# Cross-attention kernel: projections spread over the groups of a batch, oT copied by ScalarE, K stack of 64 rows, old Q form for batches 1 to 3

### What does this kernel compute?

```python
q = heads(x @ W_q)
k_t, v_t = heads(text @ W_k), heads(text @ W_v)
probs_t = softmax(q @ k_t.T * 8 ** -0.5)
text_out = probs_t @ v_t
k_ip, v_ip = heads(ip @ W_k_ip), heads(ip @ W_v_ip)
sem = l2norm(probs_t @ text) @ l2norm(ip).T
probs_ip = softmax(q @ k_ip.T * 8 ** -0.5 + 0.5 * sem) * spatial_mask
out = (text_out + probs_ip @ v_ip) @ W_out + b_out + x
```

### What was edited?

- The block of projections is cut up: K for batch b + 2 at the end of window b (with V up to batch 3), G in group 1 with the turn of K, V at the end of group 2. The context loads wait for V too.
- The oT copy goes from VectorE to ScalarE; the sum `attn_out` moves from group 3 to the end of group 2 on VectorE; the output projection now follows the group's main products.
- `k_stack` has 64 rows and five slots instead of 128 and three: two copies by ScalarE, in group 2 instead of 1, and four transfers a batch instead of eight.
- Batches 1 to 3 take the older form of Q (was: batch 1 alone), and the work for the pair of batches 2 and 3 in the pairwise form falls away. The preparation of `wq4` moves from ahead of window 0 into it.

```diff
-        k_stack = sb("k_stack", [128, KT, TOK])
+        k_stack = sb("k_stack", [64, G, TOK])
...
+        OLD = 4
+
         def halves(w, g):
 
-            if w in (0, 1):
-                return [(w + 1, g - 2 + w)] if g in (2 - w, 3 - w) else []
+            if w == 0:
+                return []
+            if w == 1:
+                return [(2, g // 2)] if g in (0, 2) else []
             m, x = (w + 4) // 2, w % 2
             return [(m, x)] if g == 0 and m < B // 2 else []
...
# sync queue
-                if has(w, ahead=1) and w != 0:
-
-                    wait(sp, s_q_store[n], 16 * (i + p))
-                    wait(sp, s_ctx_mm, b + 2)
+                if w + 2 < OLD:
+                    wait(sp, s_q_mm, b + 1)
+                    sp.dma_start(xT_sb[p][:, :, :], xT[b + 2]).then_inc(s_xT_in[p], 16)
+                if has(w, ahead=1) and w + 1 >= OLD:
+
+                    wait(sp, s_q_store[n], 16 * (i + p - 1))
+                    wait(sp, s_scores, G * b)
                     sp.dma_start(q_stack[n][:, :, :].bitcast(F32),
                                  q_d[b + 1].rearrange("g r s -> r g s")).then_inc(s_q_load[n], 16)
...
-                    for odd in range(2):
...
-                        for j in range(HG):
-                            lo = 64 * odd + 16 * j
-                            sp.dma_start(k_diag[n][32 * j:32 * j + 32, j, KT * odd:KT + (G - KT) * odd, :].bitcast(F32),
-                                         k_stack[lo:lo + 16, 0:KT - odd, :].unsqueeze(1).broadcast_to(
-                                             [16, 2, KT - odd, TOK])).then_inc((s_kd_even, s_kd_odd)[odd][n], 16)
+                    for j in range(HG):
+                        sp.dma_start(k_diag[n][32 * j:32 * j + 32, j, :, :].bitcast(F32),
+                                     k_stack[16 * j:16 * j + 16, :, :].unsqueeze(1).broadcast_to(
+                                         [16, 2, G, TOK])).then_inc(s_kd[n], 16)
...
# scalar
+            def g_staged(c, cols):
+
+                wait(act, s_ctx_mm, c + 1)
+                wait(act, s_grep[c % 2], 16 * (c // 2))
+                act.activation(g_stage[c % 2][:, NIP:NIP + TOK], pa[:, cols:cols + TOK], ACT.Copy)
+                act.activation(g_stage[c % 2][:, 0:NIP], pa[:, cols + T:cols + TOK], ACT.Copy).then_inc(s_gstage, 1)
...
             def k_stacked(b, p, i):
 
                 wait(act, s_kT, b + 2)
-                wait(act, s_kd_even[p], 64 * (i + p))
-                wait(act, s_kd_odd[p], 64 * (i + p))
-                act.activation(k_stack[:, :, :].rearrange("r k t -> r (k t)"), pa[:, 0:KT * TOK],
+                wait(act, s_kd[p], 64 * (i + p))
+                act.activation(k_stack[:, 0:KT, :].rearrange("r k t -> r (k t)"), pa[0:64, 0:KT * TOK], ACT.Copy)
+                act.activation(k_stack[:, KT:G, :].rearrange("r k t -> r (k t)"), pa[64:128, 0:(G - KT) * TOK],
                                ACT.Copy).then_inc(s_kst03, 1)
...
                     if g == 0 and has(w, ahead=1) and w != 0:
-                        gkv_stages(b, p, i, w)
-                    if g == 3 and w == 0:
+
+                        wait(act, s_k_mm, b)
+                        if w + 1 < OLD:
+                            v_staged(b + 1)
+                        k_rounded(b + 1)
+                    if g == 3 and w + 1 < OLD:
...
-                    if g == 1 and has(w, ahead=1) and w != 0:
+                    if g == 2 and has(w, ahead=1) and w != 0:
                         k_stacked(b, p, i)
+                        g_staged(b + 1, KT * TOK)
+                    if g == 3 and has(w, ahead=1) and w + 1 >= OLD:
+
+                        wait(act, s_v_mm, b)
+                        v_staged(b + 1)
+                    if g == 3 and has(w, lag=3):
+
+                        wait(act, s_oT_tr, b - 2)
+                        wait(act, s_final_mm, b - 3)
+                        act.activation(oT[0:CH, :, :].rearrange("c a s -> c (a s)"), pb[0:CH, 0:2 * S],
+                                       ACT.Copy).then_inc(s_oT, 1)
...
# vector: wq4_lo, wq4_hi and the first xq_mixed move from ahead of window 0 to its group 4
-                    for m, x in halves(w, g - (1 if w < 2 else 2)):
+                    for m, x in halves(w, g - 2):
                         qT_residue(m, x)
...
-                    if g == 3 and has(w, lag=3):
-
-                        wait(dve, s_oT_tr, b - 2)
-                        wait(dve, s_final_mm, b - 3)
-                        dve.tensor_copy(oT[0:CH, :, :].rearrange("c a s -> c (a s)"), pb[0:CH, 0:2 * S]).then_inc(s_oT, 1)
...
# tensor
+            def project_k(c):
+
+                n = c % 2
+                wait(pe, s_ctx_in[n], 16 * (c // 2 + 1))
+                wait(pe, s_ipcol, c + 1)
+                if c <= OLD:
+                    wait(pe, s_qst03, c)
+                else:
+                    wait(pe, s_vst, c - 1)
+                if c < OLD:
+                    project(pa[:, TOK:TOK + C], ctxT_sb[n], lambda k: wkv_sb[:, k, 0:C], True, True).then_inc(s_v_mm, 1)
+                project(pa[:, TOK + C:TOK + 2 * C], ctxT_sb[n], lambda k: wkv_sb[:, k, C:2 * C], True, True).then_inc(s_k_mm, 1)
+
+            def project_v(c):
+
+                wait(pe, s_gstage, c + 1)
+                project(pa[:, TOK:TOK + C], ctxT_sb[c % 2], lambda k: wkv_sb[:, k, 0:C], True, True).then_inc(s_v_mm, 1)
...
-                    if g == 0 and has(w, ahead=1) and w != 0:
-                        project_gkv(b, p, i, w)
-                    if g == 3 and has(w, lag=3):
-
-                        wait(pe, s_attn, b - 2)
-...
-                            wait(pe, s_kd_even[p], 64 * (i + p))
+                            wait(pe, s_kd[p], 64 * (i + p))
...
                     if has_group(w, g, 2):
                         transposes(b, p, g)
+                    if g == 3 and has(w, lag=3):
+
+                        wait(pe, s_attn, b - 2)
...
+                            mm = pe.transpose(pb[0:CH, c * S:(c + 1) * S], attn_out[:, c * CH:(c + 1) * CH], ident_sb[:, :])
+                        mm.then_inc(s_oT_tr, 1)
+                    if has_group(w, g, 3):
+                        mains(b, p, i, g, w)
                     if g == 3 and has(w, lag=3):
...
                             mm = pe.matmul(pb[:, 0:C], oT[:, c, :], wout_sb[:, c, :], start=(c == 0), stop=(c == 1))
                         mm.then_inc(s_final_mm, 1)
-                    if has_group(w, g, 3):
-                        mains(b, p, i, g, w)
...
+                        if w != 0:
+                            project(pa[:, KT * TOK:G * TOK - TOK], ctxT_sb[n], lambda c: ctxT_sb[n][:, c, :], True,
+                                    True).then_inc(s_ctx_mm, 1)
                         for k in range(KT):
...
+                    if g == 2 and has(w, ahead=1) and w + 1 >= OLD:
+                        project_v(b + 1)
+                    if g == 2 and w + 1 < OLD:
...
+                    if g == 4 and has(w, ahead=2):
+                        project_k(b + 2)
```

More of the change, by code:

```diff
@@ L183, in xattn_program @@
         s_grep = two(sem, "s_grep")
-        s_kd_even = two(sem, "s_kd_even")
-        s_kd_odd = two(sem, "s_kd_odd")
+        s_kd = two(sem, "s_kd")
         s_store = two(sem, "s_store")
@@ L217, in xattn_program @@
         s_k1_mm = sem("s_k1_mm")
+        s_k_mm = sem("s_k_mm")
+        s_v_mm = sem("s_v_mm")
+        s_vst = sem("s_vst")
         s_v0 = sem("s_v0")
@@ L331, in has, with nth @@
             return w is None or 0 <= w - lag + ahead < B
+        OLD = 4
         def halves(w, g):
-            if w in (0, 1):
-                return [(w + 1, g - 2 + w)] if g in (2 - w, 3 - w) else []
+            if w == 0:
+                return []
+            if w == 1:
+                return [(2, g // 2)] if g in (0, 2) else []
             m, x = (w + 4) // 2, w % 2
             return [(m, x)] if g == 0 and m < B // 2 else []
+        def nth(m, x):
+            return 2 * (m - 2) + x + 1
         def splits(w):
-            if w == 0:
-                return [2]
             m = (w + 5) // 2
@@ L398, in x_load @@
             def x_load(m):
-                wait(sp, s_xq_lo, m - 2)
-                wait(sp, s_xq_mix, m - 2)
+                wait(sp, s_xq_lo, m - 3)
+                wait(sp, s_xq_mix, m - 3)
                 sp.dma_start(xq_sb[m % 2][:, :, :], xq[m]).then_inc(s_xq_in[m % 2], 16)
             def q_stores(m):
-                wait(sp, s_qT_hi, 2 * m)
-                wait(sp, s_qT_lo, 2 * m)
+                wait(sp, s_qT_hi, nth(m, 1))
+                wait(sp, s_qT_lo, nth(m, 1))
                 for x in range(2):
@@ L417, in window @@
                     wait(sp, s_ctx_mm, b + 1)
+                    wait(sp, s_v_mm, b - 1)
+                    if w == 1:
+                        sp.wait_ge(s_k1_mm, 1)
                     sp.dma_start(ctxT_sb[p][:, :, 0:T], ctxT[b + 2]).then_inc(s_ctx_in[p], 16)
-                if has(w, ahead=1) and w != 0:
```

(152 more changed lines are left out.)

6 lines of the change are left out of this document (1 added, 5 removed).

### What does the profiler show before the change?

How to read it: one execution, slowest core, us unless ns; L and a number is a source line. 1 busy time by engine, 2 the same in 40 slices (tenths; PEclk the granted TensorE clock), 3 DMA queues, 4 the chain that set the end, 5 groups by cost and what they waited for, 6 DMA issues and landing times.

```text
span 224.7 us, 6121 instructions
## 1 busy us (share of the span) xinstructions
PE 203.6 (91%) x1533; PEld 186.5 (83%) x1533; DVE 185.8 (83%) x1157; ACT 165.5 (74%) x534; POOL 154.7 (69%) x262
## 2 busy tenths in 40 slices
PE   8997694899989998999999988999999999998994
PEld 8876593798879897989889877989898989886983
DVE  4665755898998989897989969797979897999893
ACT  2549676588977888787968868787878787886831
POOL 6036111638979696969778894969798878788870
PEclk9999999999999999999999999999999999999999
DMA  5753385783939857594839775683949584834101
GB/s 141 172 177 100 64 236 144 208 237 66 267 72 265 222 147 216 146 259 139 252 114 265 209 183 171 177 255 88 280 105 251 152 237 115 253 94 134 44 4 44
DMA packets 53052, 37.65 MB, mean 168 GB/s; under 512 B 8865, under 2 KB 48218, under 8 KB 53018
## 3 DMA queue, kind: packets, MB, share of 16 engines
q1 hardware_dynamic: 52378, 36.84, 59.7%
q10 hardware_dynamic: 640, 0.43, 0.7%
HBM read 15.50 MB, written 6.02 MB: 96 GB/s over the span
## 4 chain that ended last, share of the span: by engine, by line
DVE 38%; PE 38%; issue 7%; ACT 6%; POOL 4%; DMA 4%; SPq 2%; DVEq 0%; POOLq 0%
DVE junk L863 12%; DVE negmax L932 9%; PE pa L1081 8%; PE main_ps L1123 7%; PE main_ps L1125 6%; PE pb L1191 4%; PE probsT_ps L1105 4%; ACT probs L732 3%; DVE small L865 3%; PE score_ps L1164 3%; DVE norm L863 2%; PE main_ps L1024 2%; DVE ip_score L931 2%; DMA q_d<-qT_split 2%; DMA k_diag<-k_stack 2%
## 5 line engine op out<-in xcount | busy, mean ns | idle before, releaser
L732 ACT ACTIVATE probs<-score_ps,negmax 128x124 f32<-128x124 f32 x320 | 91.3, 383 | 11.4 <-DVE negmax L932 11.3
L863 DVE CUSTOM_DVE_ANT_0 junk<-main_ps,probs 128x124 f32<-128x124 f32 x320 | 77.9, 281 | 3.8 <-PE main_ps L1125 3.1
L1123 PE MATMUL main_ps<-main_rhs,probsT 124*128 124x137 f32 x320 | 64.8, 283 | 4.5 <-DVE small L865 4.5
L1125 PE MATMUL main_ps<-main_rhs,probsT 124*128 124x137 f32 x320 | 63.3, 279 | 0.0
L700 ACT ACTIVATE probsT<-probsT_ps 124x512 f32<-124x512 f32 x80 | 49.2, 614 | 13.4 <-PE probsT_ps L1105 13.0
L596 POOL TENSOR_TENSOR rnorm<-clamped,exponent 128x20 f32<-128x20 f32 x15 | 53.2, 3544 | 3.6 <-DVE clamped L848 3.6
L1123 PEld LDWEIGHTS main_ps<-main_rhs,probsT 124*128 124x128 f32 x320 | 48.9, 190 | 6.0 <-issue 3.4
L932 DVE TENSOR_REDUCE negmax<-score_ps 128x4 f32<-128x496 f32 x80 | 53.1, 664 | 0.0
L1125 PEld LDWEIGHTS main_ps<-main_rhs,probsT 124*128 124x128 f32 x320 | 48.7, 188 | 0.0
L1105 PE MATMUL probsT_ps<-ident_sb,probs 128*124 128x128 f32 x320 | 47.9, 272 | 0.0
L1105 PEld LDWEIGHTS probsT_ps<-ident_sb,probs 128*124 128x124 f32 x320 | 39.5, 138 | 6.0
(11 more groups left out here) (174 smaller groups left out, 301.4 us busy)
## 6 DMA issues: line engine op xcount, KB each, us to landing
main_rhs<-g_stage SPq DMA_DIRECT2D x16, 660.0 KB, 4.2
q_d<-qT_split SPq DMA_DIRECT2D x14, 320.0 KB, 5.0
q_stack<-q_d SPq DMA_DIRECT2D x14, 320.0 KB, 3.8
vrep<-vip_d SPq DMA_DIRECT2D x13, 320.0 KB, 4.6
k_diag<-k_stack SPq DMA_DIRECT2D x60, 48.0 KB, 2.9
ctxT_sb<-ctxT SPq DMA_DIRECT2D x16, 124.0 KB, 3.6
k_diag<-k_stack SPq DMA_DIRECT2D x60, 32.0 KB, 2.0
xq_sb<-xq SPq DMA_DIRECT2D x7, 256.0 KB, 4.8
```

The source lines that it names most:

```text
L732: last = act.activation(probs[p][:, h, :], score_ps[(p * G + g) % 2][:, j * TOK:j * TOK + T], ACT.Exp, bias=negmax[p][:, h:h + 1])
L863: dve.tensor_tensor_reduce(junk[:, 2 * r + a, :], u, probs[wb][:, h, :], 1.0, 0.0, ALU.mult, ALU.add, norm2[wb][:, h:h + 1])
L1123: pe.matmul(main_ps[r][:, 0:MAIN], probsT[mp][:, 2 * r, :], blk[:, RW - MAIN:RW], start=True, stop=True)
L1125: pe.matmul(main_ps[r][:, MAIN:2 * MAIN], probsT[mp][:, 2 * r + 1, :], blk[:, 0:MAIN], start=True, stop=True).then_inc(s_main, 1)
```

### How long did it take before?

| | |
|---|---|
| median of 3 runs | 226.43 us (225.44 to 226.87) |
| profiled execution | 226.59 us, span 224.7 us |
| TensorE matmul busy | 203.6 us (91%), 1533 matmuls |
| VectorE busy | 185.8 us (83%) |
| ScalarE busy | 165.5 us (74%) |
| GpSimd busy | 154.7 us (69%) |
| chain that ended last | DVE 38%, PE 38%, issue 7%, ACT 6%, POOL 4%, DMA 4% |
| granted TensorE clock | full in all 40 slices |

### What was predicted before the run?

The prediction took TensorE and VectorE in turn as the bound, 12.2 us a window. It summed 226.4 - 5 (windows) - 1.5 (start) + 1 (old Q form) = 220.9 us and predicted 220.8 us, range 215 to 227.

### What happened to the run time?

Slower: a run takes 4.0% more time than it did.

The changed kernel took 235.39 us (median of 4 runs, 234.92 to 236.56), against 226.65 us before beside it: ratio 1.040, 95% interval 1.034 to 1.046. The profiled execution took 234.92 us, its span is 233.1 us.

A forecast was written before the change was run, and what follows sets the result against it.

The forecast's parts named there:

- TensorE's projection block at the start of a window: Twelve projection matmuls, 1.53 us, keep VectorE waiting about 1.2 us a window; cutting them in three wins at most 0.7 us.
- The wait for g_stage and the longer ScalarE: Before the V projection ScalarE gets some 0.7 us more work; gain counted as 0.4 us a window, times 12: 5 us.
- Putting the main products between oT and its use: Before the output projection, four main matmuls follow the oT copy, whose wait cost TensorE about 0.5 us a window.
- The start gives 1.5 us: The wq_hi, wq_lo and xq_split work from 13.55 to 15.48 us moves behind the first maximum, saving 1.5 us.
- the old Q form costs 1 us net: Batches 2 and 3: added fp32 projections, turns and copies, less about 1 us of serial waits in windows 0 and 1.
- Four larger K transfers: Keys' DMA queue: fewer, larger transfers shorten its work, but all four must land before group 0; no time given.
- The strongest way to slower: ScalarE's group 2 row delays V and exponentials 1 us a window, old Q form costs 3 us: 229 us; slower 0.14.

### Why was the prediction wrong?

**The main cause.** The change put work on ScalarE where TensorE has to wait for it. In groups 2 and 3 ScalarE now does, in one row, the copy of the turned probabilities, two copies to `k_stack`, two to `g_stage`, the image tokens' exponentials, the text exponentials, the next probabilities and oT. TensorE, which takes its matmuls in the order of the program, needs something from that row at two points: the V projection, which writes over columns that `k_stack` is copied from and awaits the copies to `g_stage` as well, and the output projection, which needs oT. In the changed kernel the first of them holds longest. TensorE's main products of group 2 end at about 137.48 us by the chain's durations (turns of the probabilities from 136.09 for 0.45 us, then 0.94 for the four pieces of main products) and V starts at 138.34, 0.86 us later. The block then costs 0.81 us where an unhindered K block costs 0.55. Together that is 1.12 us of a window of 13.17. At the second point oT comes just in time to start but too late to load ahead: the output projection takes 0.81 us there and 0.55 with oT copied in good time, 0.26 us a window.

The runs show it. With V projected beside K, at the end of the window before, and oT copied by VectorE again, the kernel took 222.97 us, 1.8% less than the kernel before, with everything else of the change in place. With V alone moved it took 233.64 us, and the output projection waited for oT instead (its weight loads 7.7 us from 100 to 191 us, was 1.3). With oT alone given back it took 231.74 us, and the wait before V was as it had been (6.1 us). So 1.7 and 3.7 us were won by one, and 12.4 us by both.

**The second cause leans on the first.** VectorE's output sum stands ahead of the row sums of group 4, and the output projection now comes a group's main products later and behind the wait before V. VectorE stood idle 1.20 us for it, and TensorE's main products of group 4 then waited for VectorE: the turns before them end at 142.45 us (140.97 + 0.81 + 0.23 + 0.44), they start at 142.79, and the first piece costs 0.47 instead of 0.24 us, 0.57 us in all. With the sum alone put behind the row sums the kernel took 228.65 us, 6.7 us less than as changed; with V beside K as well, 225.42 us. With V and oT both out of ScalarE's row it changed nothing that can be told: 222.65 against 222.97 us. The window's 13.17 less 1.12, 0.26 and 0.57 is 11.22 us, TensorE's own work.

Point by point:

- *TensorE's projection block at the start of a window costs VectorE 1.2 us, and cutting it up gives that back, with at most 0.7 us a window of idle TensorE to win.* The mechanism held in part: VectorE's idle ahead of its score copies from 100 to 191 us fell from 9.3 to 6.9 us. The bound was not read rightly. The terms named for TensorE's own work (five groups of 1.6, 1.53, 0.81, half an xq step of 0.59, a turn of K of 0.24) add up to 10.9 us, not to the 11.5 stated. The runs have 11.2: that is what the window above leaves, and with V, oT and the output sum all moved a round of 11.55 us held 0.35 us of waiting. So with the same work for TensorE 1.0 us of the 12.2 was waiting, not 0.7.
- *The wait for g_stage and the longer ScalarE leave 0.4 us a window of gain, 5 us in all.* This is the step that failed. The wait had been seen, but 0.3 us was set against a gain of 0.7 by a guess and not laid out: copy by copy on ScalarE (0.49 for the probabilities, 0.47 and 0.38 for the K stack, 0.36 us for both g copies) against what TensorE has to do meanwhile (four main products, 0.94 us). The durations were in the trace of before, except that of the second K copy. The wait before V measured 1.12 us, and two more were put at nothing: 0.57 us at the row sums and 0.26 at the output projection. The window became 0.9 us longer instead of 0.4 shorter: 9.0 us in ten windows.
- *Putting the main products between oT and its use hides the copy.* Most of it (weight loads waited 1.3 us, were 4.0), not the last 0.26 us. But it also moved the output projection later for VectorE, whose output sum then held its row sums. The prediction followed the producer of the moved step and not its consumer.
- *The start gives 1.5 us, the old Q form costs 1 us net.* The stretch named, 13.55 to 15.48 us, is 1.93 us long. The first maximum came 2.55 us earlier, 0.54 of it from before that stretch (the first block of turns ends at 7.93 us, was 8.48), and at batch 4 the kernel was 3.2 us ahead. So the old Q form cost nothing net that shows; no run took it out alone. The gain was real and undersized: 0.5 was forecast.
- *Four larger K transfers shorten the queue's work, but all must land before group 0.* Both halves showed. With one copy and eight small transfers put back, the kernel took 241.78 us, 6.4 us more: their starts take about 0.6 us each, and all follow a copy that is made a group later than before. In the changed kernel itself no score product waited for its four. Once V and oT were out of the way, the landing of the four set the end of three windows between 50 and 180 us. The median transfer landed in 2.9 us for 48 KB and 2.0 for 32 KB before, 2.5 us for 80 KB after. The Trainium skill, "SBUF — State Buffer", section on the DMA setup-cost knee, has a roughly fixed 2 us in every transfer whatever its size; these three medians lie at or above it and do not rise steadily with the size.
- *The strongest way to slower: ScalarE's bunch in group 2 holds V and the exponentials by 1 us a window against 0.4 of gain, the old Q form costs 3 us, 229 us.* The mechanism is what happened, but the sum was wrong: 0.6 us lost in 12 windows gives 226.4 + 7.2 - 1.5 + 3 = 235.1 us, and that lay outside the range of 215 to 227. That it meets the measured 235.4 is in part luck: the wait before V with its restart measured 1.12 us, VectorE's return wait of 0.57 was not in it, and the start was 3.2 us faster instead of 1.5 slower.

What was not separated: how much of the wait before V comes from the second K copy (its run was overlaid by the eight transfers), and how much the spreading won by itself. Nor was V's own condition tried. V writes columns 128 to 287 of its bank and the g copies read 384 to 511, yet V awaits them: 0.38 us (137.92 to 138.30) of each round passes after the second K copy has ended. By the columns V needs only the K copies, and no run let it go ahead of the g copies. The three waits come to 1.95 us a window and the loss to 0.9; the kernel before had about 1.0 us of waits of its own in its 12.2 us, which are gone if its TensorE had the same 11.2 us of work.

### What carries over to other kernels?

When a step of an in-order engine is moved behind another engine's work, lay the two rows side by side from the traces: all that the other engine does between the last input it gets and the output that is needed, against all that the first has to do meanwhile. Do it again for the step that consumes the moved one, since its engine is in order too. If a wait is removed and the time hardly moves, look for the next dependence on the same row of instructions before giving the row up as the cause: here moving the V projection gave 1.7 us, giving oT back to VectorE 3.7, and both together 12.4. And check that a step waits only for what it uses.

### What did the runs show of the hardware that was not expected?

The first matmuls after a wait cost more than in a stream: the V block of four took 0.81 us behind the wait and the K block of the same shape 0.55 us; the output projection 0.81 us right behind oT and 0.55 with oT early. The trace shows the weight loads of the K block starting at 143.68 us, 0.12 ahead of its first matmul and while the block before still ran, and those of the V block only together with its first matmul at 138.34. The Trainium skill, "TensorE: Matmul & The Clock Gate", section "Single matmul latency", gives a single bf16 matmul a constant of about 166 ns above its columns at full clock. The 0.26 us here is more than that, with fp32 operands, a granted clock of 1.00 from 100 to 191 us, and the weight load in it.

With eight transfers to `k_diag` a window, SyncE's queue took about 0.6 us to start each (0.59 to 0.61 us in the chain), so eight held it for 4.5 us before the last began to land.
